# Attention with the products with V of two key steps done back to back

**Profiler page.** One profiled execution on the slowest core, in us unless ns is written; L12 is line 12 of the kernel. 1 busy time (PEld: TensorE's weight loads), 2 busy tenths in 40 slices (PEclk: granted clock), 3 DMA queues, 4 the chain that ended last, 5 costly groups with the idle time before them and its releaser, 6 DMA issues. The chain is left out here.

```text
span 2554.5 us, 40917 instructions
## 1 busy us (share of the span) xinstructions
PE 2281.1 (89%) x12842; PEld 948.8 (37%) x12843; DVE 1652.5 (65%) x2595; ACT 1459.3 (57%) x2885; POOL 184.6 (7%) x223
## 2 busy tenths in 40 slices
PE   8789999998999999899999989999987859999990
PEld 4433333322333332233333233333226736666660
DVE  8688888745888875488886558888505733333336
ACT  3246666776677677667767767777784511111115
POOL 1000000000000000000000000000001721111110
PEclk9889999999999999899999999999998779999995
DMA  7731111133111113211111220000005311111116
GB/s 222 229 98 72 56 50 61 51 104 115 72 61 62 61 56 91 76 48 34 37 36 37 79 71 22 12 5 5 5 1 185 128 55 45 45 45 45 44 41 199
DMA packets 120454, 176.32 MB, mean 69 GB/s; under 512 B 10688, under 2 KB 95936, under 8 KB 115552
## 3 DMA queue, kind: packets, MB, share of 16 engines
q1 hardware_dynamic: 104656, 103.76, 13.6%
q0 software_dynamic: 15632, 70.41, 7.6%
HBM read 83.71 MB, written 90.42 MB: 68 GB/s over the span
## 5 line engine op out<-in xcount | busy, mean ns | idle before, releaser
L740 DVE TENSOR_REDUCE a_part_max<-a_mx_ps 128x2 f32<-128x1024 f32 (+3 forms) x1152 | 1255.9, 1133 | 434.6 <-PE a_mx_ps L612 228.2
L719 ACT ACTIVATE a_p<-a_st_ps 128x512 f32<-128x512 f32 (+3 forms) x2304 | 1154.4, 564 | 513.4 <-PE a_st_ps L673 363.9
L673 PE MATMUL a_st_ps<-a_q,a_k 102*128 102x512 bf16 (+3 forms) x2304 | 735.3, 370 | 35.2 <-ACT a_p L719 20.9
L612 PE MATMUL a_mx_ps<-a_k,a_q 102*128 102x512 bf16 (+3 forms) x2304 | 676.9, 369 | 91.9 <-DVE a_part_max L740 45.1
L658 PE MATMUL a_ot_ps<-a_p,a_v 128*32 128x512 f32 (+3 forms) x4608 | 579.1, 575 | 3.8 <-ACT a_o L709 1.5
L673 PEld LDWEIGHTS a_st_ps<-a_q,a_k 102*128 102x128 bf16 x2304 | 205.6, 98 | 685.4 <-ACT a_p L719 475.5
L612 PEld LDWEIGHTS a_mx_ps<-a_k,a_q 102*128 102x128 bf16 x2304 | 207.2, 99 | 322.9 <-DVE a_part_max L740 128.5
L1345 ACT ACTIVATE e_act_gate<-e_gate_ps 128x512 f32<-128x512 f32 x71 | 42.4, 597 | 338.7 <-PE e_gate_ps L1289 338.7
L1376 DVE TENSOR_TENSOR e_hidden<-e_up_ps,e_act_gate 128x512 f32<-128x512 f32 x71 | 49.1, 692 | 184.8 <-PE e_up_ps L1289 184.8
L658 PEld LDWEIGHTS a_ot_ps<-a_p,a_v 128*32 128x32 f32 x4608 | 91.2, 108 | 203.6 <-ACT a_p L719 149.2
L1289 PE MATMUL e_gate_ps<-w,e_xsT 128*128 x284 | 135.2, 599 | 1.3 <-DVE e_xsT L1370 1.3
(11 more groups left out here) (141 smaller groups left out, 1251.2 us busy)
## 6 DMA issues: line engine op xcount, KB each, us to landing
table_x<-a_zeros POOLq DMA_DIRECT2D x37, 1032.0 KB, 4.4
w<-L_ffn_W POOLq DMA_DIRECT2D x24, 512.0 KB, 4.2
e_xs<-table_x SPq DMA_DIRECT2D x71, 129.0 KB, 2.3
v_aug<-p_v SPq DMA_DIRECT2D x16, 512.0 KB, 4.4
a_v<-v_aug SPq DMA_DIRECT2D x32, 256.0 KB, 3.4
o_heads<-a_o SPq DMA_DIRECT2D x32, 256.0 KB, 4.9
m_y<-chosen_y SPq DMA_DIRECT2D x16, 512.0 KB, 5.8
c_o<-o_heads SPq DMA_DIRECT2D x7, 1024.0 KB, 6.1
```

Source lines behind the costliest of these rows:

```text
L612: last = nc.tensor.matmul(mx_ps[slot][:, hh, 0:width], q_sb[c % SLOTS_Q][0:ROWS, h, j * P:(j + 1) * P], k_sb[0:ROWS, h, kc * CH:kc * CH + ...
L673: last = nc.tensor.matmul(st_ps[:, u % SLOTS_ST, q0:CH], k_sb[0:ROWS, h, b * P:(b + 1) * P], q_sb[c % SLOTS_Q][0:ROWS, h, q0:CH], start=Tr ...
L719: nc.scalar.activation(probs[s % SLOTS_P][:, h, q0:CH], st_ps[:, (s * HPG + h) % SLOTS_ST, q0:CH], ACT.Exp).then_inc(probs_ready, 1)
L740: nc.vector.tensor_reduce(part_max[:, HPG * j + 2 * hp:HPG * j + 2 * hp + 2, kc], mx_ps[EVENT["unit", c, i] % 2][:, :, 0:width], AX.X, ALU ...
```

**Starting point.**

| | before |
|---|---|
| median of 3 runs | 2563.2 us (2554.69 to 2563.4) |
| span of the profiled execution, beside the nearest run's time | 2554.5 us, 2554.69 us |
| TensorE (PE) busy | 2281.1 us, 89% |
| VectorE (DVE) busy | 1652.5 us, 65% |
| ScalarE (ACT) busy | 1459.3 us, 57% |
| products with V, L658 | 4608 matmuls, mean 575 ns |
| exponentials, L719 | 2304, mean 564 ns |
| maximum reductions, L740 | 1152, mean 1133 ns |

**Task.**

```python
attn = jnp.einsum('bhqd,bhkd->bhqk', q, k) / jnp.sqrt(jnp.float32(hd))
attn = attn + bias[None, :, None, :]
masked = jnp.where(causal[None, None], attn.astype(jnp.float32), jnp.finfo(jnp.float32).min)
probs = jax.nn.softmax(masked, axis=-1)
out = jnp.einsum('bhqk,bhkd->bhqd', probs, v)
```

**Patch.** The products of a step are no longer done in the step that follows. Two steps are collected, and the products of both are done one right after the other, after the third score of the next step (or after the end of the chunks, for the last two). The buffers of exponentials go from three to four. Nothing else differs.

```diff
-        SLOTS_Q, SLOTS_ST, SLOTS_P = LEAD + 1, 3, 3
+        SLOTS_Q, SLOTS_ST, SLOTS_P = LEAD + 1, 3, 4
...
-                pending = None
+                pending = []
...
                         if h == 3:
-                            pending = (c, b)
+                            pending.append((c, b))
                         for what in plan.get(u, ()):
                             max_event(g, *what)
-                        if h == 2 and pending is not None:
-                            pv(*pending)
-                pv(*pending)
+                        if h == 2 and len(pending) == 2:
+                            for step in pending:
+                                pv(*step)
+                            pending = []
+                for step in pending:
+                    pv(*step)
```

**Effect.** The kernel now needs 4.2% more time.

The changed kernel takes 2668.76 us against 2560.78 us, a ratio of 1.0421 (95% interval 1.0395 to 1.0447): 108 us lost where some 49 were forecast.

What follows compares the result with a forecast made beforehand. TensorE was taken to bound the kernel. Some 0.17 us a pair saved, against waits after the longer block, made a pair 5.87 us against 5.66; tempered to about 0.17 us lost, near 49 us: 2612 us, range 2560 to 2665.

Steps and rivals of the forecast that it cites:

- some 49 were forecast: Whole kernel: about 0.17 us a pair lost, near 49 us, giving 2612 us; chance of slower 0.70.
- The saving: Products with V on TensorE: a block of about 1.91 us in place of 2.00, some 0.17 us a pair, 49 us at most.
- one way into the products: TensorE, score to products with V: takes 0.31 us against 0.22 for such a matmul inside a maximum unit; one removed per pair.
- one way out: TensorE leaving the products with V: put at some 0.08 us, one removed in every two steps.
- The chain: After the block: second maximum reduction ends at 3.22 us, then fourth maximum unit and eighth score; next block at 3.96 us.
- the size of the added waits: TensorE after the longer block: waits make the pair 5.87 us against 5.66, despite the shorter block of 1.91 us.
- the net loss: Each pair of steps: 5.87 us against 5.66, 0.21 us lost; taken as about 0.17 us, near 49 us in all.
- if this held everywhere: All 288 pairs losing 0.21 us would add 60 us; shorter diagonal units and existing waits reduce it to near 49.
- The sum: Pair timed from the first score after the block: 3.96 us to the next block plus 1.91 us, 5.87 us.
- found not to bind first: ScalarE after the block: fifth exponential ends at 3.30 us, before which the eighth score can't start; next block at 3.96.
- The fourth buffer: Buffers of exponentials: the fourth only frees the exponentials from the later products; no size given.

**Why the prediction had the direction and missed the size.**

In what follows a step is 128 keys, a pair is two steps, and a maximum unit is the two matmuls whose result VectorE reduces to row maxima.

**The main cause.** After the change TensorE makes no scores and no maximum units for 1.86 us at a stretch in place of 1.00 us. VectorE and ScalarE run dry over that time, and in the rest of the pair they hold TensorE back, because TensorE may run only two maximum units and three scores ahead of them. VectorE is the one that holds: with its reductions cut to half the columns in both kernels the loss fell from 108 us to 28 us (2526.28 against 2498.31 us). With the exponentials cut instead it fell only to 88 us (2634.54 against 2546.31), and with both cut the changed kernel came out ahead (2465.98 against 2474.63). With the products left as late as in the change, on four buffers, but done one step at a time, the kernel took 2574.27 us, so that 94 of the 108 us come with the length of the block, and not with the delay or the buffer.

**The saving was right, and somewhat too small.** The prediction took off one way into the products (0.09 us) and one way out (0.08) in each pair: 0.17 us, 49 us over 288 pairs. With the reductions cut to half, a pair with four maximum units took 5.41 us, 0.25 less than the 2 x 2.83 = 5.66 us of two undisturbed steps before the change. The Trainium skill states in "TensorEngine Tiling (Array Packing)", Key Properties, that a change of the tiling mode drains TensorE. The trace agrees as far as it goes: the products, on 32 columns each, start 0.31 us after the score ahead of them, where one matmul of a score or a unit follows another at 0.22 us, and half of these entries are gone. No run parts the drain from other causes of the 0.09 us.

**The chain was the right one.** The prediction said that the second reduction after the block must end before the fourth maximum unit can start, and that this sets the pair. The trace shows that wait, at that unit: in a pair near 1340 us the fourth unit starts 0.68 us after the score ahead of it, where 0.22 is free. The prediction placed the first unit right behind the first score, with four units to a pair, and came to 5.87 us. That pair takes 6.10 us: its first unit comes behind two scores, which moves every reduction 0.22 us later, and its third unit is held back too (0.62 us after the two scores ahead of it began, where 0.43 is free). Of the 80 four-unit pairs that touch no masked step, 62 have two scores ahead of the first unit. Another 70 pairs have five units, which the prediction had no sum for; such a pair takes 6.79 us, but 6.51 before the change, where VectorE was late already.

**The step that failed is the size of the added waits.** The prediction counted 0.21 us a pair as the net loss, called it an upper bound "if this held everywhere", and cut it to 0.17, since units on the diagonal are shorter and some waits were there already. Measured, the loss is 108 / 288 = 0.375 us a pair, more than double. With the saving of 0.25 us beside it, the added delays are some 0.62 us a pair where the prediction had about 0.38 (0.21 + 0.17). Three things were missed. The sum took a favourable place of the units as the usual one; the common four-unit pair loses 6.10 - 5.66 = 0.44 us. ScalarE was found not to bind first, and so given no price; once the reductions are cut to half, cutting the exponentials too turns a loss of 28 us into a lead of 9. And the pairs that touch the masked steps on the diagonal were taken as milder than the rest. Added up from the starts of the blocks in the traces before and after, the 119 of them lose 0.41 us each, the other 168 0.39. The longest of all are at the ends of the chunks, where the masked steps, the turn of the maxima and ScalarE's writing of them fall together. The timeline of TensorE and ScalarE after, at one such end:

```profile
1378.26 0.60 PE L612 MATMUL a_mx_ps<-a_k,a_q 102*128 102x512 bf16 x2 [1.64 <-DVE a_part_max L743]
1378.80 3.03 PE L658 MATMUL a_ot_ps<-a_p,a_v 128*32 128x512 f32 x16
1381.76 0.40 PE L673 MATMUL a_st_ps<-a_q,a_k 102*128 102x256 bf16 x1
...
1383.22 2.42 ACT L702 ACTIVATE a_q<-a_mx_ps 3x512 bf16<-3x512 f32 x4 [0.36 <-PE a_mx_ps L622]
1384.29 0.60 PE L612 MATMUL a_mx_ps<-a_k,a_q 102*128 102x512 bf16 x2 [0.86 <-DVE a_part_max L743]
...
1385.70 0.90 PE L612 MATMUL a_mx_ps<-a_k,a_q 102*128 102x512 bf16 x2 [0.70 <-ACT a_q L702]
1386.40 1.06 PE L673 MATMUL a_st_ps<-a_q,a_k 102*128 102x512 bf16 x2
1387.25 1.06 PE L612 MATMUL a_mx_ps<-a_k,a_q 102*128 102x512 bf16 x2
...
1388.67 1.13 PE L658 MATMUL a_ot_ps<-a_p,a_v 128*32 128x256 f32 x16
```

Here a pair takes 1388.67 - 1378.80 = 9.87 us, where the same place took 6.32 us before the change (1308.00 to 1314.32). The waits are longer: 1.64 us for VectorE ahead of the block (0.85 before), and inside it 0.86 us for VectorE and 0.70 us for ScalarE (0.57 and 0.32 before). But the greater part may be a lower clock of TensorE: the block alone takes 1381.76 - 1378.80 = 2.96 us, where a block of two full steps took 1.86. The prediction had no term for the clock either; the last section says what it can have cost.

**The fourth buffer** was said only to free the exponentials from the later products. With four buffers and the products late but one step at a time the kernel took 2574.27 us against 2560.13 of the kernel before, measured beside it, so they brought no gain there. No run had the fourth buffer alone.

**What to carry to other kernels.**

A saving on the engine that bounds a kernel is only worth what the engines behind it can absorb. When work is grouped into a longer block, hold its length against the work that each consumer still has when the block starts, and not against full buffers. Two reductions would have been 2.36 us, but in a pair near 1340 us VectorE had work for the first 1.67 of the 1.86 us only, and its next unit came 1.26 us later; ScalarE had run out 0.21 us before the block began. Then price the catching up after it, with the usual order of the work and not with the best one. The Trainium skill, in "Perfetto Trace Analysis", Optimization Strategy, says that the same gap repeating on the engine that should be saturated can mean too few buffers. The trace has such a gap: in three pairs in a row (at 1338.72, 1344.60 and 1350.48 us) TensorE waits 0.31 us for VectorE ahead of the fourth or fifth maximum unit. No run gave the maxima a third buffer, so what one would be worth is not shown.

**What the runs showed of the hardware that was not expected.**

TensorE's granted clock was lower after the change, and at the end of a chunk shown above it fell right after waits. The pair of 9.87 us, the later part of it, and the middle of the attention, all after:

```profile
1378.80:1388.67 9.87, 8.31 (x43) 2.89 (x42) 5.67 (x6) 4.62 (x11) 0.00 (x0) 0.69 0.04 12
1385.00:1389.00 4.00, 3.30 (x12) 1.05 (x15) 3.03 (x3) 2.55 (x8) 0.00 (x0) 0.61 0.13 37
```

```profile
400.00:1700.00 1300.00, 1164.11 (x7155) 397.28 (x7147) 868.15 (x903) 841.97 (x1701) 31.82 (x51) 0.96 0.17 58
```

The columns are the stretch and its length, busy us (x instructions) of PE, PEld, DVE, ACT and POOL, the granted clock, the share of DMA time and GB/s. Right after the wait of 1.64 us the clock fell to the lower of its two levels (1.2 and 2.4 GHz), and a block took 2.96 us in place of 1.86. Later, after the waits of 0.86 and 0.70 us, the mean is 0.61 over 4 us, and two scores take 1387.25 - 1386.40 = 0.85 us in place of 0.44 (1341.12 to 1341.56). An estimate: a mean of 0.69 over the pair is 6.1 us at the lower level, of which at most half can be lost, 3.1 of the 3.55 us by which this pair is longer than before, when the mean was 1.00.

Over 400 to 1700 us the mean fell from 0.98 before to 0.96 after. By the same estimate that is 52 us more at the lower level in these 1300, and at most 26 us lost, less where TensorE waits anyway. Over the whole of the profiled executions (0.951 before, 0.936 after) it is at most 46 us. So the added waits may have cost some of their price twice. No run held the clock and the waits apart, and how much of the 108 us is the clock's stays open.
